# Maximum halves and LayerNorm steps reordered between the dense phase and the attention phase of a one-core fp32 block

### Which function is being tuned?

```python
xn = _layernorm(x, axis=-1)
x = x + _L0_attn_ref(xn, W_qkv, b_qkv, W_proj, b_proj) + _L0_ffn_ref(xn, wi, bi, wo, bo, lora_A, lora_B, gate_w, gate_b)

# attention
q, k, v = jnp.split(x @ W_qkv + b_qkv, 3, axis=-1)          # B, H, T, 8 each
bias = slopes[:, None, None] * jnp.minimum(idx[None, :] - idx[:, None], 0)
w = jax.nn.softmax(jnp.einsum('bhtd,bhsd->bhts', q, k) * scale + bias[None], axis=-1)
y = jnp.einsum('bhts,bhsd->bhtd', w, v) @ W_proj + b_proj

# experts
scores = softmax(hidden @ gate_w.T + gate_b); top_v, top_i = top_k(scores, 2)
for e in range(8):
    gate = (top_i == e).sum(-1) * top_v.sum(-1)
    h = relu(hidden @ wi.T + bi + (hidden @ lora_A[e].T) @ lora_B[e].T)
    out = out + gate[..., None] * (h @ wo.T + bo)
```

### What does the change do?

It does six things:

- The 16 halves that unit 0 computed for unit 1 in its steps 0 to 3 go into the last two chunks of the first phase: 64 halves instead of 48, with new numbers for each slot and a new order of the three banks. Unit 0 has none left in its steps 0 to 3.
- The inverse root of the last 16 tiles and the normalisation of chunk 4 go from VectorE's turn of chunk 1 to the start of its turn of chunk 2.
- In VectorE's turns the normalisation three chunks ahead goes from the start to behind the output addition, and the split of chunk 1 goes ahead of the first output addition.
- The squares of the last 16 tiles are spread over more places on ScalarE.
- TensorE begins with four 128 x 512 matmuls on constant data (`run_up`), for which VectorE sets a 128 x 128 tile to one.
- The query and key projections of chunk 1 take swapped banks with later waits; the addition of the last output comes at the start of step 1 of unit 0.

```diff
-FIRST_HALVES = [(v, a, j, h) for v, js in ((0, range(NT)), (1, range(NT // 2))) for j in js for h in range(2)
+FIRST_HALVES = [(v, a, j, h) for v in range(2) for j in range(NT) for h in range(2)
                 for a in range(2)]
-EARLY_HALVES = {CHUNKS - 2: [0] * 2 + [2] * 11 + [1, 1, 0, 0], CHUNKS - 1: [2] * 12 + [0] * (CT + 1)}
-HALF_BANKS = (1, 2, 5)
+EARLY_HALVES = {CHUNKS - 2: [0] * 2 + [2, 2, 2, 2, 3, 2, 2, 3, 2, 2, 3] + [2, 2, 2, 1], CHUNKS - 1: [2, 3, 3] * 4 + [0] * (CT + 1)}
+HALF_BANKS = (2, 5, 1)
...
+            def run_up(pe):
+
+                pe.wait_ge(s_warm, 1)
+                for _ in range(4):
+                    nc.tensor.matmul(psum[:, 7, :].rearrange("p (n w) -> p n w", n=CT), warm[:, :],
+                                     warm[:, :].unsqueeze(1).to_broadcast([P, CT, P]), start=True, stop=True)
...
-    LATE_SQUARES = {(0, 2, 0): range(2 * NT, 2 * NT + 2), (1, 0, 0): range(2 * NT + 12, 2 * NT + 14),
-                    (1, 0, 1): range(2 * NT + 14, TILES)}
+    LATE_SQUARES = {(0, 4): range(2 * NT, 2 * NT + 3), (1, 0): range(2 * NT + 3, 2 * NT + 5),
+                    (1, 1): range(2 * NT + 5, 2 * NT + 6), (1, 2): range(2 * NT + 6, 2 * NT + 8),
+                    (1, 4): range(2 * NT + 8, TILES)}
...
-        return FIRST_QK_BANKS[j] if c == 0 else QK_BANKS[j]
+        return FIRST_QK_BANKS[j] if c == 0 else QK_BANKS[1 - j] if c == 1 else QK_BANKS[j]
...
-            if c == 1:
-                pe.wait_ge(qk_copied, 1)
-            elif c >= 2:
+            if c >= 2:
                 pe.wait_ge(vx_copied, (c - 1) * CT + (CT if c == 2 else 3))
             for j, w in enumerate((wq, wk)):
+                if c == 1 and j == 1:
+                    pe.wait_ge(qk_copied, 1)
...
                 if c == 1 and n == 3:
-                    pe.wait_ge(qk_copied, 3)
+                    pe.wait_ge(qk_copied, 4)
...
+        norms.run_up(pe)
         norms.wait_front(pe)
...
-            pe.wait_ge(steps.half_used, len(FIRST_HALVES) - 2)
+            pe.wait_ge(steps.half_used, len(FIRST_HALVES) - 1)
         else:
-            pe.wait_ge(steps.half_used, len(FIRST_HALVES) - 1)
+            pe.wait_ge(steps.half_used, len(FIRST_HALVES))
...
-            if c + 3 < CHUNKS and c != 1:
-                norm(c + 3, 1 - par)
+            if c == 2:
+                norms.rsqrt(dve, 3)
+                norm(c + 2, par)
             if c + 1 < CHUNKS:
                 gate_sum(c + 1, 1 - par)
-            if c == 1:
-                norms.rsqrt(dve, 3)
-                norm(c + 3, 1 - par)
             if c + 2 < CHUNKS:
                 copy_products(c + 2, par)
                 choose(c + 2, par)
+            if c == 0:
+                split_qk(1, 1)
             if c + 1 < CHUNKS:
                 add_output(dve, c, par)
-            if c == 0:
-                split_qk(1, 1)
+            if c + 3 < CHUNKS and c != 1:
+                norm(c + 3, 1 - par)
...
-    FIRST = len(FIRST_HALVES)
+    FIRST = len(FIRST_HALVES) - RINGED
...
-        return None if beyond(t, v + 1 + part) else (t, v + 1 + part)
+        return None if beyond(t, v + 1 + part) or first(t, v) and part == 0 else (t, v + 1 + part)
...
-                if i == 0 and k == 0 and first(t, v):
+                if i == CT and k == 0 and first(t, v):
                     dense.wait_ring(pe)
```

More of the change, by code:

```diff
@@ L157, in build @@
             shifted = tmp("shifted_bits", [P, TILES], I32)
-            warm = tmp("warm", [P, 2])
+            warm = tmp("warm", [P, P])
+            warmed = tmp("warmed", [P, 1])
             GROUPS = (slice(0, CT), slice(CT, NT), slice(NT, 2 * NT), slice(2 * NT, TILES))
@@ L297, in start_vector @@
             def start_vector(dve):
-                nc.vector.memset(warm[:, 0:1], 1.0).then_inc(s_warm, 1)
+                nc.vector.memset(warm[:, :], 1.0).then_inc(s_warm, 1)
                 row_sums(dve, 0)
@@ L308, in start_scalar @@
                 act.wait_ge(s_warm, 1)
-                nc.scalar.activation(warm[:, 1:2], warm[:, 0:1], ACT.Sqrt)
+                nc.scalar.activation(warmed[:, :], warm[:, 0:1], ACT.Sqrt)
                 square(act, 0)
@@ L317, in load_exp @@
                 act.wait_ge(s_root, 3)
-                nc.scalar.activation(warm[:, 1:2], warm[:, 0:1], ACT.Exp)
+                nc.scalar.activation(warmed[:, :], warm[:, 0:1], ACT.Exp)
+            def run_up(pe):
[3 more added lines that the diff above has]
+                                     warm[:, :].unsqueeze(1).to_broadcast([P, CT, P]), start=True, stop=True)
             norms = Steps()
+            norms.run_up = run_up
             norms.load_exp = load_exp
@@ L914, in body @@
                                          bias=bcol[:, BI + f + k:BI + f + k + 1]).then_inc(in1_used, 1)
-                    if (c, f, k) in LATE_SQUARES:
-                        norms.square(act, 3, LATE_SQUARES[c, f, k])
+                    if k == 0 and (c, f) in LATE_SQUARES:
+                        norms.square(act, 3, LATE_SQUARES[c, f])
                 if c == CHUNKS - 1 and f == 2:
@@ L924, in body @@
                     gate(c + 1)
+                    if (c, 1) in LATE_SQUARES:
+                        norms.square(act, 3, LATE_SQUARES[c, 1])
                 elif f == 0:
@@ L939, in body @@
                 gate_bias(c, par)
-            if c == 0:
-                norms.square(act, 3, range(2 * NT + 2, 2 * NT + 12))
+            if (c, NF) in LATE_SQUARES:
+                norms.square(act, 3, LATE_SQUARES[c, NF])
         norms.start_scalar(act)
@@ L1489, in ring_halves @@
             for n in range(*SPREAD[i % CT]):
-                if first(t, v) and i == LAG - 1 and n == SPREAD[i][0] + 2:
-                    dense.add_last_output(dve)
                 j, h, a = RING_ORDER[n]
@@ L1497, in body @@
             for i in range(NT):
+                if first(t, v) and i == LAG - 1:
+                    dense.add_last_output(dve)
                 if target(t, v, i // CT):
```

### Where does the old version spend its time?

The page is one execution under the profiler, slowest core; times in us unless marked ns, Lnnn a source line. Parts: engine busy times, 40 slices in busy tenths (PEclk is TensorE's granted clock), DMA queues, the critical chain, the costliest instruction groups (busy, mean ns, idle before and its releaser), DMA issues.

```text
span 839.1 us, 24647 instructions
## 1 busy us (share of the span) xinstructions
PE 810.2 (97%) x8492; PEld 361.4 (43%) x8492; DVE 768.1 (92%) x1473; ACT 616.0 (73%) x808; POOL 321.4 (38%) x542
## 2 busy tenths in 40 slices
PE   5888999999999999999999999999999999999998
PEld 3445565444444434434344434344444343444445
DVE  6988785898999999999999999999999999999933
ACT  6663555336788788788888787887888788787884
POOL 1443555343333334333333334334333333343341
PEclk9999999999999999999999999999999999999999
DMA  6238433020111111111111111111111111112002
GB/s 178 66 98 198 112 92 83 2 75 2 42 42 42 43 44 46 56 52 43 45 40 40 40 40 40 40 40 40 40 40 41 41 40 48 53 46 54 3 27 77
DMA packets 42037, 46.02 MB, mean 55 GB/s; under 512 B 7516, under 2 KB 30812, under 8 KB 41992
## 3 DMA queue, kind: packets, MB, share of 16 engines
q1 hardware_dynamic: 41992, 45.43, 19.8%
HBM read 30.33 MB, written 14.68 MB: 54 GB/s over the span
## 4 chain that ended last, share of the span: by engine, by line
PE 91%; DVE 4%; issue 1%; ACT 1%; DMA 1%; SPq 1%; POOL 0%; DVEq 0%; POOLq 0%; ACTq 0%
PE psum L1346 34%; PE psum L450 21%; PE psum L1314 17%; PE psum L800 3%; PE psum L779 3%; PE psum L771 2%; PE psum L765 2%; PE psum L739 1%; PE psum L722 1%; PE psum L1382 1%; DVE res L980 1%; PE psum L1357 1%; SPq L1118 1%; PE psum L528 1%; PE psum L749 1%
## 5 line engine op out<-in xcount | busy, mean ns | idle before, releaser
L487 DVE TENSOR_REDUCE negmax<-psum 128x1 f32<-128x512 f32 x976 | 589.9, 683 | 7.4 <-PE psum L450 7.3
L1456 ACT ACTIVATE probs<-psum 128x1024 f32<-128x1024 f32 x512 | 497.2, 1022 | 120.6 <-PE psum L1314 120.3
L1277 POOL TENSOR_TENSOR probs<-probs,factor 128x256 f32<-128x256 f32 x256 | 187.1, 731 | 382.6 <-ACT probs L1456 382.5
L1346 PE MATMUL psum<-probs,v_stage 128*32 128x256 f32 x4096 | 324.3, 391 | 1.0 <-issue 0.6
L450 PE MATMUL psum<-k_stage,q_stage 63*128 63x128 bf16 (+7 forms) x1792 | 245.2, 289 | 1.6 <-DVE negmax L472 0.6
L1314 PE MATMUL psum<-q_stage,k_stage 63*128 63x128 bf16 (+7 forms) x1792 | 217.2, 287 | 2.4 <-issue 1.4
L450 PEld LDWEIGHTS psum<-k_stage,q_stage 63*128 63x128 bf16 (+1 forms) x1792 | 110.9, 94 | 154.3 <-issue 94.7
L1346 PEld LDWEIGHTS psum<-probs,v_stage 128*32 128x32 f32 x4096 | 82.0, 108 | 117.0 <-issue 109.9
L1314 PEld LDWEIGHTS psum<-q_stage,k_stage 63*128 63x128 bf16 (+1 forms) x1792 | 80.9, 94 | 113.4 <-ACT probs L1456 88.2
L681 POOL TENSOR_TENSOR hid<-relu 128x512 f32<-128x512 f32 x32 | 42.5, 1343 | 72.3 <-ACT relu L921 71.9
L913 ACT ACTIVATE relu<-psum,bcol 128x512 f32<-128x512 f32 x32 | 22.0, 687 | 58.9 <-PE psum L771 58.9
(11 more groups left out here) (99 smaller groups left out, 460.0 us busy)
## 6 DMA issues: line engine op xcount, KB each, us to landing
k_stage<-k_parts SPq DMA_DIRECT2D x64, 192.0 KB
q_parts<-parts SPq DMA_DIRECT2D x48, 128.0 KB, 2.4
k_parts<-parts SPq DMA_DIRECT2D x48, 128.0 KB, 2.4
q_stage<-q_parts SPq DMA_DIRECT2D x64, 96.0 KB
factor<-in_factors SPq DMA_DIRECT2D x32, 128.0 KB, 2.5
k_stage<-in_k_rows SPq DMA_DIRECT2D x64, 48.0 KB
out<-acc SPq DMA_DIRECT2D x8, 256.0 KB, 2.3
q_stage<-in_const_rows SPq DMA_DIRECT2D x64, 6.0 KB
```

The lines of the kernel that those rows point to most:

```text
L487: nc.vector.tensor_reduce(negmax[:, slot_of(v), j, a, h:h + 1], psum[:, bank, :], AX_X, ALU.max, negate=True).then_inc(half_used, 1)
L1277: nc.gpsimd.tensor_tensor(tile, tile, factor[:, slot], ALU.mult).then_inc(d_ready, 1)
L1346: ins = nc.tensor.matmul(y_ps[g:g + VP, cols], v_stage[:, slot, i, a, :], probs[:, (2 * i + c) % PROBS, a, cols], start=(i == 0 and begins ...
L1456: nc.scalar.activation(probs[:, n % PROBS], psum[:, bank:bank + 2, :], ACT.Exp).then_inc(e_ready, 1)
```

### What were the times without the change?

| | before |
|---|---|
| time, median of 3 runs | 840.87 us (838.49 to 842.47) |
| time of the profiled execution | 840.92 us |
| its span | 839.1 us |
| TensorE (PE) busy | 810.2 us, 97% |
| VectorE (DVE) busy | 768.1 us, 92% |
| ScalarE (ACT) busy | 616.0 us, 73% |
| GpSimd (POOL) busy | 321.4 us, 38% |
| row maxima in the second phase (L487) | 976 reductions, 589.9 us of DVE |
| row maxima in the first phase (L472) | 48 reductions, 30.6 us of DVE |
| exponentials (L1456) | 512, 497.2 us of ACT |

### Faster or slower?

Change in run time: +1.4%.

The change made the kernel slower: 852.76 us (median of 4 runs, 851.3 to 854.9) against 840.96 us (median of 4), a ratio of 1.0141 (95% interval 1.0128 to 1.0155), so 11.8 us more. The profiled execution took 854.9 us, with a span of 851.9 us.

The account below looks back on a forecast made before the run. The prediction took VectorE's order to hold TensorE up at the front and VectorE to be the limit from 155 us. Front 6 us off, moved halves 7 - 2 = 5 us on: net -1 us, 840.0 us, range 833.0 to 847.0.

Parts of the forecast that it names:

- the reordered front: Before 155 us: less waiting of TensorE and VectorE, 3.7 + 1.5 + 1, about 6 us off.
- the halves: End of the first phase and first unit: sixteen moved reductions, 7 us on less 2 us back, 5 us on.
- About 2.7 us of VectorE were idle in the last two chunks, so 9.7 us of reductions push the end back by only 7.: From 155.3 to 194.0 us: sixteen more reductions, 9.7 us, less 2.7 us idle on VectorE, 7 us on.
- The first unit gives 2 us back.: First half of the first unit, 194.1 to 207.0 us: without its 16 reductions 11 us instead of 13.
- The last inverse-root chain goes where TensorE has other work, and saves its wait of 3.7 us.: Chain at 61.7 to 68.4 us, moved one chunk later: TensorE's wait before chunk 3's value projection goes, 3.7 us off.
- The split ahead of the first addition and the run-up give 1.5 + 1 us.: Front: the split fills half of VectorE's 2.9 us wait, 1.5 us; the run-up before 17 us lets perhaps 1 through.
- Everything behind keeps its length.: Behind the first half of the first unit: no change in time, TensorE and VectorE both being full there.
- The strongest way to slower is 846 us.: Late chain delays chunk 4's values, front gives only 2 us, first unit nothing: 5 us on, 846 us; slower 0.22.

### Why was the prediction wrong?

It forecast 840 us, no change, within 833 to 847; 852.76 us was measured, 11.8 us over the 840.96 of before. The main cause is VectorE: the 16 moved maximum reductions landed in a stretch where VectorE had no time left. They cost 8.7 us when they were moved alone, and 10.0 us on top of the reordered front, which is all else of the change, most of it ahead of 155 us. With the 64 early reductions over half their columns and TensorE's work unchanged, the changed kernel took 842.76 us, the same as the kernel with the reordered front and the halves left in place. The reordered front, forecast to save 6 us, cost another 1.8. So the forecast missed by more at the front (7.8 us) than at the halves (5 us forecast, 10.0 measured), though the halves are the larger part of the loss.

- **"About 2.7 us of VectorE were idle in the last two chunks, so 9.7 us of reductions push the end back by only 7."** This step failed. VectorE's timeline before has no idle entry between the first early reduction at 155.3 us and the last at 194.0; it was busy for 37.4 of 38.6 us. The 2.7 us were a remainder, from 38.6 us less 29 for reductions, whose busy time on the page was 30.6, and a rough 7 for splits, gate and additions. With the halves alone moved the same stretch became 48.3 us: 9.6 us more, 0.60 us for each of 16, and 1.3 us of small gaps were left as before. Such a remainder takes in whatever the estimates left out. Whether there is room must be read from the idle entries.

- **"The first unit gives 2 us back."** Right, and slightly low: from the last early reduction to the steady phase it was 13.2 us before and 10.5 after, so 2.7 us back, with and without the reordered front. Four output tiles on TensorE and the first exponentials stayed. VectorE now idles there: 4.5 us ahead of the last output addition and 4.8 us ahead of the first reduction of the second phase, where it idled about 2 us in all before. That is the other face of the loss: work moved out of the first unit left a hole of about 9 us, and made the full stretch in front of it longer by as much.

- **The clock, which the prediction left out.** Behind waits for VectorE, TensorE's granted clock fell from 2.4 to 1.2 GHz for part of the last two chunks: in the profiled execution it was 0.68 from 178 to 184 us and 0.54 from 190 to 196. Eight matmuls of the output tiles took 2.1 us instead of 1.1, and now VectorE waited for TensorE, 1.44 and 1.26 us at a time. The 64 reductions took 54.0 us there, with two falls; 51.1 us, with one, in an execution of the change whose only difference was that the last inverse-root chain (it comes next), its normalisation and its squares stood at their old places; and 48.3 us in an execution with only the halves moved, where the clock was full in this stretch. So it cost up to 5.7 us in one execution: against an execution with the same front and the halves left in place (span 839.9 us) the change's 851.9 us are 12.0 us more, 9.6 - 2.7 = 6.9 for the halves and 5.7 for the clock, less 0.6 by which the first early reduction came sooner. What it cost in the median is not settled. The profiled executions of the change and of the halves alone are the slowest and the fastest of four each, and the medians leave 10.0 - 8.7 = 1.3 us for all that the two parts do to each other; but 2.1 us of the 8.7 do not show in the profiled execution, and the mean clock over the span was lower in all four executions of the change (0.988 to 0.990) than in the four with only the halves moved (0.991 to 0.994). The Trainium skill, "TensorE: Matmul & The Clock Gate", section "HAM oscillation — how this bites in real kernels", describes such a return to the half rate in a kernel whose matmuls wait between bursts. In this trace too the fall came behind waits, each of them under 2 us; yet the same waits, 2.7 us in four, left the clock full with only the halves moved, so they did not bring it every time. A run that filled the waits with extra matmuls kept the clock full but lengthened the stretch to 55.9 us by their own time, and proves nothing on this.

- **"The last inverse-root chain goes where TensorE has other work, and saves its wait of 3.7 us."** This step failed in sign. The chain is twelve small operations of VectorE, each of which needs the one before. One chunk later it stands right ahead of the normalisation of chunk 4, whose transposes TensorE reached 5.4 us too early. The old wait, for the copies of chunk 3, did go, from 3.7 to 0.6 us, while that of chunk 2 grew from 1.6 to 2.7. Put back at its old place, with the halves in the first unit and the rest of the reordering kept, the kernel took 837.96 us instead of 842.76. So moving the chain, together with the normalisation of chunk 4 and the squares, cost 4.8 us. The move was not even needed for the old wait: with the chain at its old place and the rest of the reordering, the same two waits were 0.7 and 0.2 us. A part of the 4.8 us may be the clock, whose granted value from 80 to 100 us was 0.83 with the chain moved and 1.00 with it put back.

The chain at its new place, on VectorE, and what GpSimd did meanwhile (start us, us, instructions), both from the trace of the kernel after:

```profile
73.92 1.19 DVE L230 TENSOR_SCALAR shifted_bits<-var 128x16 int32<-128x16 int32 x1
...
77.60 1.26 DVE L210 SCALAR_TENSOR_TENSOR square_of<-guess 128x16 f32<-128x16 f32 x1
78.89 1.19 DVE L213 TENSOR_TENSOR ratio<-square_of,var 128x16 f32<-128x16 f32 x1
80.11 1.18 DVE L216 SCALAR_TENSOR_TENSOR guess<-ratio,guess 128x16 f32<-128x16 f32 x1
81.33 0.17 DVE L210 SCALAR_TENSOR_TENSOR square_of<-guess 128x16 f32<-128x16 f32 x1
...
82.04 1.11 DVE L240 TENSOR_SCALAR xn<-acc,negmean,rstd 128x128 f32<-128x128 f32 x4
```

```profile
72.22 2.86 POOL L691 TENSOR_TENSOR hid<-relu 128x512 f32<-128x512 f32 x2 [6.95 <-ACT relu L932]
...
77.56 2.49 POOL L691 TENSOR_TENSOR hid<-relu 128x512 f32<-128x512 f32 x2 [0.45 <-ACT relu L932]
80.00 1.27 POOL L664 TENSOR_TENSOR acc<-acc,brow 128x512 f32<-128x512 f32 x1
```

The same small operation takes 1.26 us while GpSimd is in a 512-column addition and 0.17 us once it has ended, at 81.3 us. So the chain took 9.3 us, from 72.7 to 81.9, where it had taken 4.6 before (61.7 to 66.3), and TensorE waited for its end. Put back at its old place, with the rest of the reordering, it met GpSimd's additions too, for three of its operations, and took 6.4 us (57.3 to 63.8). The Trainium skill, "GPSIMD Engine Reference", section "1. Specifications", lists GpSimd's SBUF interfaces as shared with VectorE, with contention for VectorE's instructions with two SBUF inputs or in a two-port mode. This trace agrees for the operations with two inputs, as the one of 1.26 us above; one with a single input was slow as well, 1.19 us at 73.92, and the trace doesn't show in which mode it ran. No run moved the chain away from GpSimd's additions at its new place, so how much of the 4.8 us is the slowing and how much the place was not separated.

- **"The split ahead of the first addition and the run-up give 1.5 + 1 us."** Not contradicted, but not shown: all of the reordering but the chain, together, gave 3.0 us (837.96 against 841.01 us), and in that sum are things that the prediction did not put there. The two waits for copies all but went without the chain being moved, about 1 us was lost again in the second phase, and TensorE's waits for ScalarE from 20 to 90 us grew from 4.8 to 7.4 us. The eight first value matmuls fell from 3.89 to 2.05 us, as forecast, and the wait ahead of the first output addition from 2.9 to 1.8 us, 1.1 us off where 1.5 were forecast. No run took the two apart, so that the sum comes near 2.5 us may be luck.

- **"Everything behind keeps its length."** This step missed by about 1 us. From the start of the steady phase to the end of the span it was 631.9 us before and 632.0 with only the halves moved, but 632.9 to 633.0 us in each of the five with the reordered front and no matmuls added. The cause is open; the code of that phase is the same.

- **"The strongest way to slower is 846 us."** It named the late chain, rightly, but was too small on both sides: 7 us on for the halves and 2 us off for the front, where 8.7 to 10 on, with what the first unit gave back taken off, and 1.8 on were measured.

Sum, by medians: -3.0 us for the run-up, the split and the other orders, +4.8 for the chain, +10.0 for the halves on top, which is the measured 11.8 us. Each term is the difference of two measured kernels, so that they add up is no proof of them.

### What carries over to other kernels?

Before work is moved between stages, find the engine that does it and look for idle entries of that engine in the stage that receives it. A remainder of estimates is not room. If that engine is full there too, the whole cost is added there, and only what the stage that loses the work shrinks by comes back: 9.6 us on and 2.7 us off here, at a full clock.

A chain of small dependent operations that is moved later moves its reader's wait as well: name the next instruction of the waiting engine that needs its end, and look at what GpSimd runs at the new time.

A kernel that makes TensorE wait in many small pieces should be priced with the clock at risk: the same 64 reductions took 48.3 us at the full clock, 51.1 us with one fall of it and 54.0 us with two.

### What did the runs show of the hardware that was not expected?

Instructions added to TensorE's program far ahead of a loop can slow the loop. With one matmul more ahead of each of 27 halves in the first phase (8,554 matmul instructions instead of 8,500), the time rose by 59 us over the change; all but about 3 us of it came behind the first phase, about 8 us for each of seven stops. The instruction queue's packets rose from 27 to 91 (0.44 to 1.49 MB). At each stop TensorE stood 3.5 to 3.9 us, and in the one shown it ran at a granted clock of 0.50 for the next 8 us. The loop's own code was the same. The seven other kernels of this case, with 8,492 or 8,500 matmul instructions, all had 27 packets, and at the same places of the loop TensorE stood for 0.3 us at most. The likeliest reading is that the added code shifted the loop so that part of it had to be fetched again each turn; no run tested the position by itself. The 1 us that the second phase lost with the reordered front came without more packets.
